# Layer 0's weights combined by VectorE from a laid-out copy, dense inputs loaded already turned

**Profile.** How to read it: one execution, slowest core, us unless ns; L and a number is a source line. 1 busy time by engine, 2 the same in 40 slices (tenths; PEclk the granted TensorE clock), 3 DMA queues, 4 the chain that set the end, 5 groups by cost and what they waited for, 6 DMA issues and landing times.

```text
span 1413.6 us, 14716 instructions
## 1 busy us (share of the span) xinstructions
PE 1337.7 (95%) x5496; PEld 443.2 (31%) x5496; DVE 1159.6 (82%) x534; ACT 502.3 (36%) x732; POOL 645.6 (46%) x677
## 2 busy tenths in 40 slices
PE   3499999999999999999999999999999999999997
PEld 3123333333333333333333333333333333333333
DVE  0169999999998888889999888888999888888871
ACT  0234333334333433433343333344333333433311
POOL 6777455545454445435454553544555440201111
PEclk8599999999999999999999999999999999999997
DMA  7587787877778777768787767767788776676610
GB/s 166 136 239 221 225 235 216 227 221 223 218 215 220 208 206 201 212 192 226 219 221 220 212 202 209 201 202 218 225 220 225 202 211 203 192 211 204 188 30 0
DMA packets 75237, 283.52 MB, mean 201 GB/s; under 512 B 31047, under 2 KB 39882, under 8 KB 42270
## 3 DMA queue, kind: packets, MB, share of 16 engines
q1 hardware_dynamic: 57598, 275.48, 67.9%
q0 software_dynamic: 16384, 4.23, 3.2%
q10 hardware_dynamic: 1184, 2.88, 0.5%
HBM read 278.30 MB, written 4.20 MB: 200 GB/s over the span
## 4 chain that ended last, share of the span: by engine, by line
PE 71%; DVE 18%; POOL 4%; issue 4%; ACT 2%; DMA 1%; POOLq 0%; ACTq 0%; DVEq 0%
PE accs L463 52%; DVE prod L408 17%; PE acc L452 7%; PE wide L442 5%; POOL emb L220 4%; PE exch L484 2%; PE exch L478 1%; PE wide L434 1%; PE exch L479 1%; DVE parts L397 1%; ACT xp L327 1%; ACT xp L326 1%; DMA emb<-in_tbl,idx 1%; PE exch L490 1%; DMA idx<-in_ids 0%
## 5 line engine op out<-in xcount | busy, mean ns | idle before, releaser
L408 DVE TENSOR_TENSOR prod<-kept,xp 128x2048 f32<-128x2048 f32 x512 | 1142.7, 2282 | 185.0 <-PE accs L463 155.4
L463 PE MATMUL accs<-prod,w2s 128*64 128x512 f32 x2048 | 978.7, 601 | 25.5 <-DVE prod L408 25.5
L463 PE MATMUL accs<-prod,w1s 128*64 128x512 f32 x2048 | 964.6, 600 | 3.7 <-DVE prod L408 3.7
L220 POOL DMA_INDIRECT emb<-in_tbl,idx x512 | 485.3, 948 | 152.0 <-issue 145.7
L463 PEld LDWEIGHTS accs<-prod,w1s 128*64 128x64 f32 x2048 | 257.8, 137 | 428.3 <-issue 425.4
L463 PEld LDWEIGHTS accs<-prod,w2s 128*64 128x64 f32 x2048 | 252.1, 136 | 195.1 <-DVE prod L408 96.9
L307 ACT ACTIVATE sq<-wide 128x1024 f32<-128x1024 f32 x160 | 163.3, 1021 | 320.2 <-PE wide L442 320.2
L249 POOL TENSOR_TENSOR x3y<-x3y 64x512 f32<-64x512 f32 x32 | 40.7, 1271 | 451.0 <-ACT x3y L336 451.0
L452 PE MATMUL acc<-sq,u 128*64 128x512 f32 x640 | 188.5, 599 | 0.2 <-ACT sq L307 0.2
L229 POOL TENSOR_TENSOR zin<-zin 128x512 f32<-128x512 f32 x32 | 41.0, 1280 | 142.6 <-ACT zin L330 142.5
L296 ACT CAST x<-wide 128x512 fp32r<-128x512 f32 x32 | 18.7, 585 | 196.8 <-PE wide L434 196.8
(11 more groups left out here) (38 smaller groups left out, 350.1 us busy)
## 6 DMA issues: line engine op xcount, KB each, us to landing
kept<-x_rows SPq DMA_DIRECT2D x256, 512.0 KB, 4.3
kept<-x_rows SPq DMA_DIRECT2D x512, 256.0 KB, 5.1
emb<-in_tbl,idx POOLq DMA_INDIRECT x512
x_rows<-fields SPq DMA_DIRECT2D x32, 128.0 KB
prod<-in_sel_fold ACTq DMA_DIRECT2D x1, 2560.0 KB, 10.1
w1s<-in_L_rec_W SPq DMA_DIRECT2D x4, 128.0 KB
w2s<-in_L_rec_W SPq DMA_DIRECT2D x4, 128.0 KB
wt<-in_W_top SPq DMA_DIRECT2D x1, 512.0 KB
```

The lines of the kernel that those rows point to most:

```text
L220: pool.indirect_dma_start(emb[t % 2][:, m, :], None, tables[m], bass.IndirectOffsetOnAxis(ap=idx[:, t, m:m + 1].bitcast(U32), axis=0)).the ...
L408: nc.vector.tensor_tensor(prod[:, BUFS * (layer - 1) + n % BUFS, :, :], kept[:, q % KEPT, :, :], xp[layer][:, :].unsqueeze(1).to_broadcast ...
L463: return mm(accs[64 * (layer - 1):64 * layer, s % 2, :], wk[layer][:, t, :], prod[:, BUFS * (layer - 1) + n % BUFS, i, :], start=t == 0, s ...
```

**Timings so far.**

- time, median of 3 (lowest to highest): 1414.67 us (1414.51 to 1415.03)
- profiled execution: its own time; span: 1415.66 us; 1413.6 us
- mean granted TensorE clock: 0.981
- busy: PE, DVE, ACT, POOL: 95%, 82%, 36%, 46%
- chain that ended last: PE 71%, DVE 18%, POOL 4%, issue 4%, ACT 2%, DMA 1%

**Task.**

```python
e = stack([tbl_f[ids[:, f]] for f in range(32)], axis=1)      # (B, 32, 16)
x0 = e; xk = x0; outs = []
for W in (W0, W1, W2):
    xk = relu(einsum('bmd,bhd,mhk->bkd', x0, xk, W))
    outs.append(sum(xk, axis=2))
z = concatenate(outs, axis=1)                                  # (B, 192)
h = concatenate([z, dense_ctx], axis=1)
h = maximum(h @ W_top1 + b_top1, 0)
h = maximum(h @ W_top2 + b_top2, 0)
y = h @ W_top3
```

**Modification.** The host lays W0 out in the order of the squares: `w0_pairs` holds the two weights of each pair of fields (zero where there is none), `w0_all` holds for each field all its weights as first and as second factor. VectorE adds the two halves, sums `w0_all` over its 64 entries (32 partitions, 4,096 elements each), halves the pairs, and corrects the rows of the single fields; it writes `u` itself. `sel_fold`, the 40 matmuls and ScalarE's copy are gone. The dense inputs come turned and with their row of ones from DRAM, straight into `z3d`; the 16 transposes, VectorE's four copies and GpSimd's memset are gone. The three new loads are issued by ScalarE's queue.

```diff
         flat = prod[:, :, :, :].rearrange("p a b n -> p (a b n)")
-        fold = flat[:, 0:8 * FOLD].rearrange("p (a c) -> p a c", c=FOLD)
-        at = 8 * FOLD
-        w0_in = flat[:, at:at + 8 * K].rearrange("p (a c) -> p a c", c=K)
-        at += 8 * K
-        sums_raw = flat[:, at:at + ST * 128].rearrange("p (a c) -> p a c", c=128)
+        pairs_in = flat[:, 0:2 * ST * K].rearrange("p (a t k) -> p a t k", a=2, t=ST)
+        at = 2 * ST * K
+        all_in = flat[0:M, at:at + 2 * M * K].rearrange("p (m k) -> p m k", k=K)
+        at += 2 * M * K
+        wsum = flat[0:M, at:at + K]
+        at += K
+        ident = flat[:, at:at + 128]
+        at += 128
+        sums_raw = flat[:, at:at + ST * 128].rearrange("p (t c) -> p t c", c=128)
         at += ST * 128
-        dense_in = flat[:, at:at + BT * (ND + 1)].rearrange("p (a c) -> p a c", c=ND + 1)
+        twice = flat[:, at:at + ST * K].rearrange("p (t k) -> p t k", k=K)
...
             sp.dma_start(idx[:, 0, :], ids[0:NB, :]).then_inc(s_ids0, 16)
-            sp.dma_start(ident[:, :], identity).then_inc(s_const, 16)
-            sp.dma_start(dense_in[:, :, 0:ND], dense.rearrange("(t p) f -> p t f", p=NB)).then_inc(s_const, 16)
-            sp.dma_start(sums_raw[:, :, :], sel_sums).then_inc(s_const, 16)
+            sp.dma_start(ident, identity).then_inc(s_const, 16)
+            sp.dma_start(sums_raw, sel_sums).then_inc(s_const, 16)
             sp.dma_start(idx[:, 1:BT, :], ids[NB:B, :].rearrange("(t p) f -> p t f", p=NB)).then_inc(s_ids, 16)
...
-            pool.memset(dense_in[:, :, ND:ND + 1], 1.0).then_inc(s_ones, 1)
             pool.wait_ge(s_ids0, 16)
             gather(0, 0, M)
...
-            act.dma_start(w0_in[:, :, :], w0.rearrange("m h k -> (m h) k").rearrange("(a p) k -> p a k", p=128))\
-                .then_inc(s_w0, 16)
-            act.dma_start(fold[:, :, :], sel_fold).then_inc(s_w0, 16)
+            act.dma_start(pairs_in, w0_pairs).then_inc(s_w0, 16)
+            act.dma_start(all_in, w0_all).then_inc(s_w0, 16)
+            act.dma_start(z3d[K:K + ND + 1, :], dense_t).then_inc(s_dense, 16)
...
-            act.wait_ge(s_fold, 1)
-            nc.scalar.copy(u[:, :, :], exch[:, 0:ST * K].rearrange("p (t k) -> p t k", k=K)).then_inc(s_u, 1)
             split_high(0)
             take_x0(0)
...
-            dve.wait_ge(s_const, 16 * 3)
-            nc.vector.tensor_copy(sums[:, :, :], sums_raw[:, :, :]).then_inc(s_sel, 1)
-            nc.vector.tensor_copy(ident_r[:, :], ident[:, :]).then_inc(s_sel, 1)
-            dve.wait_ge(s_dtr, 1)
-            for c, bank in enumerate((wide[:, 0, :], wide[:, 1, :], xp[1][:, :], xp[2][:, :])):
-                nc.vector.tensor_copy(z3d[K:K + ND + 1, c * BLK:(c + 1) * BLK], bank[0:ND + 1, :])\
-                    .then_inc(s_dt, 1)
+            dve.wait_ge(s_const, 16 * 2)
+            nc.vector.tensor_copy(sums[:, :, :], sums_raw).then_inc(s_sel, 1)
+            nc.vector.tensor_copy(ident_r[:, :], ident).then_inc(s_sel, 1)
+
+
+
+            dve.wait_ge(s_w0, 16 * 2)
+            nc.vector.tensor_tensor(twice, pairs_in[:, 0, :, :], pairs_in[:, 1, :, :], ALU.add)\
+                .then_inc(s_wadd, 1)
+            nc.vector.tensor_reduce(wsum, all_in.rearrange("p m k -> p k m"), AXIS.X, ALU.add).then_inc(s_wadd, 1)
+            dve.wait_ge(s_wadd, 2)
+            nc.vector.tensor_scalar(u[:, :, :], twice, 0.5, None, ALU.mult).then_inc(s_wadd, 1)
+            dve.wait_ge(s_wadd, 3)
+            nc.vector.scalar_tensor_tensor(u[0:M, 0, :], wsum, -0.5, twice[0:M, 0, :], ALU.mult, ALU.add)\
+                .then_inc(s_u, 1)
...
-            pe.wait_ge(s_const, 16 * 3)
-            pe.wait_ge(s_ones, 1)
-            banks = (wide[:, 0, :], wide[:, 1, :], xp[1][:, :], xp[2][:, :])
-            for b in range(BT):
-                last = nc.tensor.transpose(banks[b // 4][0:ND + 1, b % 4 * NB:(b % 4 + 1) * NB],
-                                           dense_in[:, b, :], ident[:, :])
-            last.then_inc(s_dtr, 1)
-            pe.wait_ge(s_w0, 16 * 2)
-            for t in range(ST):
-                for a in range(8):
-                    last = mm(exch[:, t * K:(t + 1) * K], fold[:, a, t * 128:(t + 1) * 128], w0_in[:, a, :],
-                              start=a == 0, stop=a == 7)
-            last.then_inc(s_fold, 1)
             pe.wait_ge(s_sel, 2)
-            pe.wait_ge(s_dt, 4)
             turn(0)
             pe.wait_ge(s_u, 1)
             for t in range(ST):
                     l0_tile(0, t - 1)
             l0_tile(0, ST - 1)
             pe.wait_ge(s_w12, 16 * 8)
+            pe.wait_ge(s_dense, 16)
             pe.wait_ge(s_wtop, 16 * 6)
...
-    m, h = _np.arange(M)[:, None, None], _np.arange(M)[None, :, None]
-    col = _np.arange(FOLD)[None, None, :]
-    shift, a = col // M, col % M
-    z = (a + shift) % M
-    pair = ((m == a) & (h == z)) | ((m == z) & (h == a) & (shift < M // 2))
-    own = 1.0 * ((m == a) & (h == a)) - 0.5 * ((m == a) ^ (h == a))
-    sel_fold = _np.where(shift == 0, own, _np.where(shift <= M // 2, 0.5 * pair, 0.0)).astype(_np.float32)
-    sel_fold = sel_fold.reshape(M * M // 128, 128, FOLD).transpose(1, 0, 2)
+    w0 = _np.asarray(inputs["L0_rec_W0"])
+    w0_pairs = _np.zeros((128, 2, ST, K), _np.float32)
+    for s in range(M // 2 + 1):
+        for a in range(M):
+            row, tile = s % 4 * M + a, s // 4
+            w0_pairs[row, 0, tile] = w0[a, (a + s) % M]
+            if s < M // 2:
+                w0_pairs[row, 1, tile] = w0[(a + s) % M, a]
+    w0_all = _np.concatenate([w0, w0.transpose(1, 0, 2)], axis=1)
+    dense_t = _np.concatenate([_np.asarray(inputs["dense_ctx"]).T, _np.ones((1, B), _np.float32)])
```

More of the change, by code:

```diff
@@ L12 @@
 ALU = mybir.AluOpType
+AXIS = mybir.AxisListType
 B, M, D, K = 2048, 32, 16, 64
@@ L21 @@
 ST = 5
-FOLD = 128 * ST
 GT = 4
@@ L62, in next_pair, with tower @@
     return (n // 8 + 1, n % 8) if n // 8 + 1 < PAIRS else (None, None)
-def tower(nc, dense, ids, tables, w_top1, b_top1, w_top2, b_top2, w_top3, w0, w1, w2,
-          sel_sums, sel_fold, identity, x0_rows, out):
+def tower(nc, dense_t, ids, tables, w_top1, b_top1, w_top2, b_top2, w_top3, w0_pairs, w0_all, w1, w2,
+          sel_sums, identity, x0_rows, out):
     with ExitStack() as ctx:
@@ L75, in sem @@
             return ctx.enter_context(nc.semaphore(name))
-        ident = sb("ident", [128, 128])
         ident_r = sb("ident_r", [128, 128], F32R)
@@ L132, in tower @@
         s_sel = sem("selectors_ready")
[L133 to L136, removed]
+        s_dense = sem("dense_loaded")
+        s_wadd = sem("w0_added")
         s_u = sem("u_ready")
@@ L551, in dram @@
         return nc.dram_tensor(f"in_{name}", a.shape, _mybir.dt.from_np(a.dtype), kind="ExternalInput").ap()
-    args = {n: dram(n, inputs[n]) for n in inputs}
+    args = {n: dram(n, inputs[n]) for n in inputs if n not in ("dense_ctx", "L0_rec_W0")}
     p = _np.arange(128)[:, None, None]
@@ L560 @@
     sel_sums = (((p % M == q % M) | (p % M == (q % M + shift) % M)) & (shift <= M // 2)).astype(_np.float32)
-    m, h = _np.arange(M)[:, None, None], _np.arange(M)[None, :, None]
-    col = _np.arange(FOLD)[None, None, :]
-    shift, a = col // M, col % M
-    z = (a + shift) % M
-    pair = ((m == a) & (h == z)) | ((m == z) & (h == a) & (shift < M // 2))
-    own = 1.0 * ((m == a) & (h == a)) - 0.5 * ((m == a) ^ (h == a))
-    sel_fold = _np.where(shift == 0, own, _np.where(shift <= M // 2, 0.5 * pair, 0.0)).astype(_np.float32)
-    sel_fold = sel_fold.reshape(M * M // 128, 128, FOLD).transpose(1, 0, 2)
+    w0 = _np.asarray(inputs["L0_rec_W0"])
[8 more added lines that the diff above has]
+    dense_t = _np.concatenate([_np.asarray(inputs["dense_ctx"]).T, _np.ones((1, B), _np.float32)])
     x0_rows = nc.dram_tensor("x0_rows", (PAIRS, 2, M, BLK), FP32, kind="Internal").ap()
     out = nc.dram_tensor("out_0", (B, 1), FP32, kind="ExternalOutput").ap()
-    tower(nc, args["dense_ctx"], args["ids"], [args[f"tbl_{f}"] for f in range(M)],
+    tower(nc, dram("dense_t", dense_t), args["ids"], [args[f"tbl_{f}"] for f in range(M)],
           args["W_top1"], args["b_top1"], args["W_top2"], args["b_top2"], args["W_top3"],
-          args["L0_rec_W0"], args["L0_rec_W1"], args["L0_rec_W2"],
-          dram("sel_sums", sel_sums), dram("sel_fold", sel_fold),
+          dram("w0_pairs", w0_pairs), dram("w0_all", w0_all), args["L0_rec_W1"], args["L0_rec_W2"],
+          dram("sel_sums", sel_sums),
           dram("identity", _np.eye(128, dtype=_np.float32)), x0_rows, out)
```

**Predicted.** The prediction took GpSimd's first-tile gather to bound the first 45 us, not TensorE; removed and added work both cost the path 0 us, leaving 1414.4 us, range 1411.5 to 1416.8, within 0.2% at 0.70.

**Effect.** About level: a run takes 0.22% more time than it did.

The changed kernel takes 1418.03 us (median of 34 runs, 1416.32 to 1419.68) against 1414.84 us for the kernel before (34 runs, 1413.94 to 1415.84). The ratio is 1.0022, with a 95% interval of 1.0017 to 1.0027: slower by 3.2 us. The profiled execution has a span of 1415.9 us, 2.3 us more than before.

A forecast was written before the change was run, and what follows sets the result against it.

The forecast's parts named there:

- The sum of 0 us: Whole kernel: removed work takes nothing from the path, `u` costs it nothing, the loop is untouched; 0 us in total.
- TensorE's fold was off the path: Kernel start: fold copied to `u` by 26.08 us, removed work ended 18.4 us before the gather wait ended; saves 0 us.
- The step that failed is the ids' load: Kernel start, first ids' load: a few tenths of a us either way on the sum of 0 us.
- the first tile's 32 DMAs: First 45 us: GpSimd's indirect DMAs set the pace, last issued at 42.16 us, ScalarE's split at 44.52 us.
- one or two contractions gained or lost at 0.9 us each: TensorE's early contractions: full clock saves 0.9 us each, near 1412 us; a later rise loses as much, near 1416 us.
- The rival named for slower: First tile's gather: VectorE's reduce holds GpSimd up 0.55 us per 1.01 us, ending 4 us later, 1419 us; slower overall 0.14.
- 8 were estimated: VectorE's reduce of 4,096 strided elements: some 8 us, at L397's rate of 1.01 us for 512.
- The one gather of 1.49 us: GpSimd's gather beside L397 took 1.49 us, its neighbours 0.94; taken as a sign that VectorE's reduce could slow gathers.
- The clock came as expected: TensorE before its first turn: same clock expected as before, since it had also idled 21 us at that point.

**Why the prediction was wrong.**

The kernel was forecast unchanged, 1414.4 us with a range of 1411.5 to 1416.8; it took 1418.03 us, 3.2 us more than before (1414.84). The main cause is that the first tile's ids, by which GpSimd gathers, arrive late. The changed kernel's first load on ScalarE's queue (`w0_pairs`) comes in packets of 2,560 bytes where W0 came in packets of 256, and rows of 16 KB (`w0_all`) follow it; the 16 KB of ids beside them land 4.67 instead of 2.30 us after their issue, and the first gather starts at 5.70 instead of 3.32 us. With the new loads held back until the ids had landed, the changed kernel took 1415.54 us: 2.49 of the 3.19 us came back. (The sum of 0 us on the 1414.67 us known then gives 1414.7; the prediction has no term for the 0.3 us by which it went below that.)

- **That TensorE's fold was off the path was right.** `u` waited for nobody before and waits for nobody now: it is ready at 20.9 us, and the first split of a gathered tile starts at 46.87 us. Taking away the fold, the transposes and 2,560 KB of load gave back nothing.
- **The step that failed is the ids' load, which was given "a few tenths either way" with no row behind it.** It measured 2.38 us. The prediction had named the gather as what sets the pace, and so what starts the gather counts in full; but it looked at when the removed loads ended and not at what the new ones put beside the ids. Up to 3.2 us ScalarE's queue moves the same bytes (0.29 MB against 0.30 MB) in 107 packets instead of 951, and the ids' own queue gets 77 packets through instead of 200. With `w0_pairs` laid out for 256-byte packets, the same 320 KB, the gather started at 3.51 us and the kernel took 1415.97 us. In the kernel before, W0 in 2,048-byte packets moved the gather from 3.32 to 4.14 us. The Trainium skill, "DMA: Bandwidth & Descriptors", section "Queues, rings and completion order", says that each DMA engine goes round the queues that have work and changes between them at packet boundaries, and its section "Issuing engines are not separate DMA queues" that loads issued by different engines share the same DMA engines; 77 packets against 200 go with both, though no view shows an engine's turns one by one. How the 2.38 us divide between the packets of 2,560 bytes and the 16 KB rows of `w0_all` right behind is open: with only `w0_all` and the dense inputs held the ids landed after 3.29 us in the profile, 1.4 us sooner, but the time was 1417.33 us, only 0.70 us better; and with small packets in front the ids had landed before `w0_all` came on.
- **The path was cut off too early.** The prediction followed the gather through the first tile's 32 DMAs, and then priced layer 0's first contractions on TensorE (52 to 61 us). The chain of waits of the kernel before stays on the gather until the second tile's has landed: ScalarE's split at 90.76 us had waited 2.46 us for it. In one profile each of ten kernels the span ends 1322.8 to 1322.9 us after that split. So one or two contractions gained or lost at 0.9 us each, which the prediction priced for the clock, go into that wait and not into the time by this chain. The profiles bear it out as far as they go: the second of these contractions took anything from 1.29 to 1.97 us in the ten, and what follows the split stayed the same.
- **The rest of the loss, some 0.7 us, came from TensorE's instructions, which the prediction did not look at.** With the loads held in both kernels, the changed one still took 0.71 us more (1415.54 against 1414.83). It has 96 matmul records fewer on TensorE (5,400 against 5,496; each has a weight load beside it), and a 16 KB load of TensorE's instructions moved from the quiet stretch around 50 us to 83 to 92 us, among the last packets of the second tile's gather. Putting 48 one-column matmuls in front, 96 records and 2.54 us of work, moved it back, and the changed kernel with its loads held took 1414.51 us; six large matmuls, 7.70 us of work in 12 records, left it there, and it took 1415.81 us. So the number of TensorE's instructions makes this part, not its work. That the load does it by holding up the gather is argued: from the start of the 64th gather, the second tile's last, to the split that waits for it, profiles with the load in that stretch take 8.12 to 9.56 us, those without 7.39 to 8.11 us, one profile each. In the pair of profiles of before and after this doesn't show (8.11 and 8.12 us); the profiled execution of before was a long one, 1415.66 us. The Trainium skill, "Runtime: NRT & Kernel Launch", section "Instruction fetch mechanics", says that engines refill their instructions in blocks of 16 KiB through a DMA queue and that the cost is mostly hidden; the block's size agrees, but here a block's place went with 0.7 to 1.3 us of the time.
- **The rival named for slower, that VectorE's reduce holds GpSimd's gather up by 4 us, was wrong.** The reduce of 4,096 elements took 6.97 us (8 were estimated), and the gathers beside it stayed at 0.94 us. The one gather of 1.49 us that was read as a hint has its like after the change too (1.46 us), beside the split's subtraction and not beside the reduce.
- **The clock came as expected.** The early contractions take 1.97 and 1.94 us and then 1.08 us; before it was 1.97 us twice and then 1.08 us.

**What to carry to other kernels.**

When a gather or another chain starts on a small load, keep other loads off the queues until it has landed, or see that those beside it come in small packets: one wait ahead of them brought the changed kernel from 1418.03 to 1415.54 us and cost the kernel before nothing (1414.83 us), while packets of 2,560 bytes with 16 KB rows behind them made the gather 2.4 us late. Follow the chain of waits until it leaves an engine for good, before pricing what stands beside it. Taking work off an engine also moves its instruction loads, and kernels in which a block of them came near a landing that sets the end took 0.7 to 1.3 us more here.

**What the runs showed of the hardware.**

- A gather beside full queues lands later: the 32nd of the kernel before, with GpSimd's queue almost alone, lets the split start 2.36 us after its own start (42.16 to 44.52 us), the 64th, with the loads of `kept` at 99.1% of the 16 engines, 8.11 us after its own (7.4 to 9.6 us in the ten kernels).
- The granted clock says 1.00 for a stretch that has no clock record ahead of it. After the change TensorE first works at 49 us, the trace's first clock record begins at 58.9 us, and the stretch of 50 to 56 us reads:

```profile
50.00:56.00 6.00, 3.23 (x9) 0.91 (x9) 0.00 (x0) 3.53 (x4) 4.72 (x5) 1.00 0.17 29
```

The column before the last two is the clock. The contraction that starts in it takes 1.97 us, as it did before the change at a granted 0.50, against 1.08 us later on: the engine ran at 1.2 GHz of its two levels. The mean clock of 0.992 against 0.981 before is that gap in the records, not a gain: before, the records hold 0.50 from 26.5 to 57.2 us, and half of these 30.7 us is 0.011 of the span.
